# Projecting the output of two pairs of heads together in an eight-core attention kernel

### What is the reference?

```python
qkv = einsum('oc,bct->bot', qkv_w, xn) + qkv_b       # q, k, v: 64 channels for each of 8 heads
weight = softmax(einsum('bct,bcs->bts', q * scale, k * scale))
a = einsum('bts,bcs->bct', weight, v)                # attention times v
h = einsum('oc,bct->bot', proj_w, a) + proj_b        # output projection: sums over all heads
out = (x + h) / sqrt(2)                              # layer 1: out = x + h
```

### Which lines change?

The four output projections of the second pair (`HELD`, p = 1) are not scheduled by themselves. Their high and low parts stay in larger buffers `o_hi` and `o_lo` (six places in place of two), their weights in one of three buffers `w_o`. The projections of the third pair (`MERGED`, p = 2) then run twelve matmuls into one bank, six for each pair, and VectorE adds the result once. The second half of the second v goes from step 16 to 15, the second half of q of pair 2 from 18 to 17, the first half of k of pair 3 from 20 to 18, and the halves of q of pair 3 from 22 and 24 to 21 and 22. The scratch for dynamic DMA is made smaller.

```diff
+HELD, MERGED = 1, 2
...
             step = 8 * p + 2 * quarter + 5
-            for part in range(2):
+            for part in range(0 if p == HELD else 2):
                 if step + 2 + part < STEPS - 1:
                     items[step + 2 + part].append(("proj", p, quarter, part))
...
-                       (10, ("k", 2, 0)), (12, ("k", 2, 1)), (14, ("q", 2, 0)), (16, ("v", 1, 3)), (18, ("q", 2, 1)),
-                       (20, ("k", 3, 0)), (20, ("k", 3, 1)), (22, ("q", 3, 0)), (24, ("q", 3, 1))):
-
-        items[step].insert(0 if item in (("q", 2, 0), ("q", 2, 1), ("q", 3, 0)) else len(items[step]), item)
+                       (10, ("k", 2, 0)), (12, ("k", 2, 1)), (14, ("q", 2, 0)), (15, ("v", 1, 3)), (17, ("q", 2, 1)),
+                       (18, ("k", 3, 0)), (20, ("k", 3, 1)), (21, ("q", 3, 0)), (22, ("q", 3, 1))):
+
+        items[step].insert(0 if item == ("q", 2, 0) else len(items[step]), item)
...
-        wo = [sb(f"w_o{i}", [P, 2, KC, P], F32R) for i in range(2)]
+        wo = [sb(f"w_o{i}", [P, 2, KC, P], F32R) for i in range(3)]
...
-        o_hi = sb("o_hi", [P, 2, 256], F32R)
+        o_hi = sb("o_hi", [P, 6, 256], F32R)
...
-        o_lo = sb("o_lo", [P, 2, 256], F32R)
+        o_lo = sb("o_lo", [P, 6, 256], F32R)
...
-            return wo[pair % 2][:, part] if kind == "o" else wt[kind][:, part]
+            return wo[pair % PAIRS % 3][:, part] if kind == "o" else wt[kind][:, part]
+
+        def o_place(p, quarter):
+
+            return quarter if p == HELD else 4 + quarter % 2
...
                 _, p, quarter, part = key
+                pairs = (HELD, MERGED) if p == MERGED else (p,)
                 if quarter == 0 and part == 0:
 
-                    pe.wait_ge(w_ready["o"], 1).then_inc(w_ready["o"], -1)
-                if part == 0:
+                    pe.wait_ge(w_ready["o"], len(pairs)).then_inc(w_ready["o"], -len(pairs))
+                    pe.wait_ge(o_split, 4 * len(pairs) - 3).then_inc(o_split, 3 - 4 * len(pairs))
+                elif part == 0:
                     pe.wait_ge(o_split, 1).then_inc(o_split, -1)
                 out = start_small(layer, key)
+                terms = [(pair, wl, o) for pair in pairs for wl, o in ((HI, o_hi), (HI, o_lo), (LO, o_hi))]
                 for i in range(2):
-                    for n, (wl, o) in enumerate(((HI, o_hi), (HI, o_lo), (LO, o_hi))):
-                        last = nc.tensor.matmul(out[:, i * 256:(i + 1) * 256], wo[p % 2][:, wl, 2 * part + i, :], o[:, quarter % 2, :], start=n == 0, stop=n == 2)
+                    for n, (pair, wl, o) in enumerate(terms):
+                        last = nc.tensor.matmul(out[:, i * 256:(i + 1) * 256], w_tile("o", pair, wl)[:, 2 * part + i, :], o[:, o_place(pair, quarter), :],
+                                                start=n == 0, stop=n == len(terms) - 1)
                 last.then_inc(to_dve, 1)
...
-    nc = bacc.Bacc("TRN2", target_bir_lowering=False, num_devices=1)
+    nc = bacc.Bacc("TRN2", target_bir_lowering=False, num_devices=1, dynamic_dma_scratch_size=4096)
```

More of the change, by code:

```diff
@@ L483, in keep_o @@
                 act.sem_inc(pt_used, 1)
-                nc.scalar.activation(o_hi[:, quarter % 2, :], ps_m[n][:, 0:256], ACT.Identity, bias=bias_at(layer, p, 2))
+                nc.scalar.activation(o_hi[:, o_place(p, quarter), :], ps_m[n][:, 0:256], ACT.Identity, bias=bias_at(layer, p, 2))
                 own(nc.scalar.activation(o_sum[:, quarter % 2, :], ps_m[n][:, 0:256], ACT.Identity, bias=bias_at(layer, p, 2)))
@@ L784, in rest_w, with rest_o @@
                 pool.sem_inc(w_ready[kind], 1)
-            def rest_o(quarter):
+            def rest_o(p, quarter):
                 pool.wait_ge(o_out, 1).then_inc(o_out, -1)
-                nc.gpsimd.tensor_tensor(o_lo[:, quarter % 2, :], o_sum[:, quarter % 2, :], o_hi[:, quarter % 2, :].bitcast(F32), ALU.subtract).then_inc(o_split, 1)
+                nc.gpsimd.tensor_tensor(o_lo[:, o_place(p, quarter), :], o_sum[:, quarter % 2, :], o_hi[:, o_place(p, quarter), :].bitcast(F32), ALU.subtract).then_inc(o_split, 1)
             def inverse_root():
@@ L816, in _ @@
                         if key[0] == "pv":
-                            rest_o(key[2])
+                            rest_o(key[1], key[2])
                     for n, kind, pair, at in passes(layer):
```

### What does the profiler show before the change?

How to read it: one execution, slowest core, us unless ns; L and a number is a source line. 1 busy time by engine, 2 the same in 40 slices (tenths; PEclk the granted TensorE clock), 3 DMA queues, 4 the chain that set the end, 5 groups by cost and what they waited for, 6 DMA issues and landing times. The chain is left out here.

```text
span 484.0 us, 8495 instructions; the slowest of 8 cores (478.2 to 484.0 us)
## 1 busy us (share of the span) xinstructions
PE 449.7 (93%) x2756; PEld 293.8 (61%) x2756; DVE 368.4 (76%) x502; ACT 252.5 (52%) x437; POOL 214.4 (44%) x205
## 2 busy tenths in 40 slices
PE   0499999999999999889999999999999999988995
PEld 0377666666665665445877766666666666644584
DVE  3647776888888878888664777688888878888842
ACT  1626565555556545544642756555554655444464
POOL 1034455545545544643441545554554554345421
PEclk9999999999999999988999999999999999999899
DMA  8301789987898888889500078788888785787762
GB/s 197 109 0 20 153 166 194 219 200 166 179 206 190 189 172 203 175 197 206 132 1 2 22 179 196 177 205 197 188 199 182 172 196 129 163 187 164 177 177 101
DMA packets 30715, 76.08 MB, mean 157 GB/s; under 512 B 8656, under 2 KB 9680, under 8 KB 30672
## 3 DMA queue, kind: packets, MB, share of 16 engines
q1 hardware_dynamic: 26928, 68.73, 61.0%
q10 hardware_dynamic: 3744, 6.82, 8.1%
HBM read 10.51 MB, written 2.10 MB: 26 GB/s over the span
## 5 line engine op out<-in xcount | busy, mean ns | idle before, releaser
L773 POOL TENSOR_SCALAR probs<-probs,row_inv 128x1024 f32<-128x1024 f32 x120 | 134.8, 1123 | 201.5 <-POOLq L772 104.5
L576 DVE TENSOR_REDUCE neg_max<-ps_scores 128x1 f32<-128x1024 f32 x128 | 155.1, 1213 | 79.1 <-DVEq L575 78.5
L459 ACT ACTIVATE probs<-ps_scores,neg_max 128x1024 f32<-128x1024 f32 x120 | 134.2, 1118 | 132.4 <-ACTq L455 131.5
L592 DVE STREAM_TRANSPOSE probs_blocks<-probs 128x1024 f32<-128x1024 f32 x120 | 147.0, 1225 | 0.0
L349 PE MATMUL ps_scores<-k_heads,q_heads 64*128 64x512 f32 x512 | 132.0, 635 | 8.3 <-ACT probs L459 7.4
L380 PE MATMUL ps_small<-probs_t,v_pixels 128*64 128x256 f32 x1024 | 117.3, 382 | 0.8 <-PEq L289 0.8
L380 PEld LDWEIGHTS ps_small<-probs_t,v_pixels 128*64 128x64 f32 x1024 | 72.7, 137 | 36.1 <-issue 1.6
L349 PEld LDWEIGHTS ps_scores<-k_heads,q_heads 64*128 64x128 f32 x512 | 44.9, 189 | 58.8 <-issue 45.4
L395 PEld LDWEIGHTS ps_small<-o_hi,w_o 128*128 128x128 f32 x256 | 44.7, 193 | 37.8 <-issue 37.6
L395 PE MATMUL ps_small<-o_hi,w_o 128*128 128x256 f32 x256 | 62.3, 308 | 1.1 <-PEq L289 1.1
L317 PE MATMUL ps_small<-xs,w_k 128*128 128x512 f32 x192 | 49.1, 406 | 4.3 <-DVE xs L676 3.5
(11 more groups left out here) (63 smaller groups left out, 225.6 us busy)
## 6 DMA issues: line engine op xcount, KB each, us to landing
probs_t<-probs_blocks SPq DMA_DIRECT2D x480, 128.0 KB, 2.7
w_stage<-w ACTq DMA_DIRECT2D x26, 256.0 KB, 5.0
acc<-x SPq DMA_DIRECT2D x8, 256.0 KB, 6.2
probs_t<-w SPq DMA_DIRECT2D x4, 256.0 KB, 10.1
y<-acc SPq DMA_DIRECT2D x4, 256.0 KB, 2.1
y<-acc SPq DMA_DIRECT2D x8, 128.0 KB, 1.9
w_stage<-w SPq DMA_DIRECT2D x2, 256.0 KB, 10.1
per_partition<-pm SPq DMA_DIRECT2D x1, 20.0 KB, 7.1
```

Source lines behind the costliest of these rows:

```text
L459: nc.scalar.activation(probs_of(layer, u), ps_s[n % SLOTS][:], ACT.Exp, bias=neg_max[:, u % 2:u % 2 + 1], accum_out=row_sum[:, u % 2:u % 2 ...
L576: nc.vector.tensor_reduce(neg_max[:, u % 2:u % 2 + 1], ps_s[(2 * layer * STEPS + u) % SLOTS][:], AX_X, ALU.max, negate=True).then_inc(max_ ...
L592: done = nc.vector.transpose(blocks[g % 3][:, :, :, u % 2, u // 2 % 2, :].rearrange("p t c i -> p c t i"), probs_of(layer, u).rearrange("p ...
L773: nc.gpsimd.tensor_scalar(probs_of(layer, u), probs_of(layer, u), row_inv[:, u % 8:u % 8 + 1], 1.0, ALU.mult, ALU.mult).then_inc(probs_rea ...
```

### How fast was the old version?

| what | value |
|---|---|
| time, median of 3 runs (lowest to highest) | 485.61 us (485.43 to 486.17) |
| span of the profiled execution, slowest core (core 4) | 484.0 us |
| span of the other cores | 478.2 (core 5) to 481.9 us (core 1) |
| mean granted TensorE clock: core 4, core 1, core 5 | 0.983, 0.989, 0.999 |
| TensorE matmul busy | 449.7 us (93%) |
| VectorE busy | 368.4 us (76%) |
| ScalarE busy | 252.5 us (52%) |
| GpSimd busy | 214.4 us (44%) |
| VectorE additions of projections (L602) | 64 of 654 ns (median) |

### Faster or slower?

The kernel needs nearly the same time, 0.34% more.

The changed kernel takes 487.55 us (median of 9 runs) against 485.61 us (also of 9) of the kernel before; the two medians by themselves differ by 0.40%. The ratio is 1.0034, with a 95% interval of 1.0024 to 1.0045: slower by a third of a per cent.

A forecast was written before the change was run, and what follows sets the result against it. The prediction took TensorE to bound the kernel: 478.2 us plus 4.0 of waits (about 482), plus 3.2 for lowered clock (485.2), plus 1.6 for measured over profiled time, made 486.8 us, range 483.0 to 489.5.

The forecast's parts named there:

- TensorE bounds, VectorE's savings pay little: Around the change TensorE sets the pace; 16 fewer VectorE additions, 10.5 us in all, lie where VectorE waits for scores.
- A wait of about 2.7 us in step 16: Step 16, left with no projection or v part, gets a new TensorE wait of about 2.7 us a layer.
- Late waits of about 1.0 us in steps 24, 26 and 28: A twelve-matmul group of 1.7 us leaves about 1.0 us of each wait, against 1.85 us in steps 26 and 28 before.
- the added time at full clock: TensorE's waits go from 3.7 to 5.7 us a layer: +2.0 a layer, +4.0 us in all.
- the base of that sum: The 478.2 us at full clock to which the forecast added 4.0 us, giving about 482 us.
- The clock on the slowest core, 3.2 us kept of 5.8: The slowest core lost 5.8 us more to lowered clock before the change; 3.2 us of this was expected to remain.
- the forecast's strongest counter-case: If no wait lowers the clock on any core, 5.8 us go against the 4.0 added: 483.6 us.
- the 1.6 us added for the measured time over the profiled one: Added last to 485.2 us, because the measured time exceeds the profiled one by 1.6 us.
- the rival explanation: Twelve-matmul groups lengthen the late steps that also hold attention times v, and this alone makes the kernel slower; no chance given.

### Why was the prediction right, and where it was not?

The main cause of the measured 1.9 us (485.61 to 487.55) is the place of one v part. Moved from step 16 to step 15, while the merging takes the projection out of step 16 too, it leaves that step empty, and TensorE waits 2.75 us in each layer. With that part alone put back in step 16 the changed kernel took 478.27 us, 9.3 us less; the rest of the change, the other moved parts and the smaller scratch for DMA too, stood as it was.

- TensorE bounds, VectorE's savings pay little: right. VectorE's additions fell by 10.6 us, and its idle time before the row maxima rose by 9.8 us.
- A wait of about 2.7 us in step 16: right, 2.74 to 2.75 us on all eight cores in both layers. The chain that sets it is scores, maximum, exponential, next scores, one after the other, because the next scores need the slot in PSUM that the exponential frees. By the Trainium skill, Perfetto Trace Analysis, section Optimization Strategy, the same gap repeated on the engine that should be saturated can mean that SBUF or PSUM is short for the next tile; the trace agrees as far as the slot is what is waited for (2.74 to 2.75 us each time, released by the exponential). That a fourth slot would take the wait away was not tried.
- Late waits of about 1.0 us in steps 24, 26 and 28, in place of 1.85 in steps 26 and 28: right in kind, 1.13 to 1.14 us.
- The step that missed in size is the added time at full clock, +2.0 us a layer and +4.0 in all (478.2 + 4.0 was put down as about 482), with TensorE said to stand still only in steps 26 and 28 before and its work unchanged. On core 5, whose clock was not lowered in layer 0 by either kernel, the stretch from the scores in step 15 to the first k part of layer 1 took 117.44 us before (130.45 to 247.89) and 119.07 us after (130.22 to 249.29): +1.63, so about 3.3 us for two layers. The sum had left out waits that the change took away: 0.16 us twice before scores that need a new q part, and the wait in step 30, 0.26 us on this core. Counting them and the late waits as measured gives 6.16 - 4.27 = +1.89. The rest is in work that the forecast put at nothing: TensorE's busy time in the stretch fell by 0.34 us (111.84 to 111.50) and its whole idle time rose by 1.97 (5.60 to 7.57). So the +2.0 of waiting is right in total, but by misses that cancel: the three late waits are 0.4 us longer in sum than forecast, and the small waits of before are gone. Why the busy time fell, with no matmul removed, is open; the profile models the ends of matmuls.
- The wait in step 30 also makes the base of that sum a matter of the core. On the six cores with unslowed scores in layer 0 the stretch took 117.28 to 118.96 us before, nearly all of the difference being this wait (0 to 1.77 us); after, it took 119.07 to 119.08 on the four such cores. The forecast started from the fastest core.
- The clock on the slowest core, 3.2 us kept of 5.8: right in size, though it was an estimate with no sum behind it. The forecast expected shorter late waits to spare a part; they spared all (no scores behind them were slowed), and the new wait alone made the loss. On core 7 of the changed kernel, which shows lowered clock in both layers, the same stretch of layer 0 took 120.70 us (131.08 to 251.78), 1.63 us more than on core 5; twice that is 3.3 us. With the wait filled by twelve matmuls whose result is thrown away, the granted clock stayed at 1.00 there, the cores' spans came together at 481.1 to 482.2 us, and the kernel took 484.21 us. This is also close to the forecast's strongest counter-case, 483.6 us if no wait lowered the clock.
- That the total came so near, 486.8 forecast and 487.55 measured, is in part luck. The added time at full clock was 0.7 us too high, the clock's share 0.1 to 0.3 us too low (485.0 - 478.2 - 3.3 = 3.5 on the slowest core), and the 1.6 us added for the measured time over the profiled one were 1.8 in the profiled run, which at 486.76 us was the fastest of the nine.
- That the merging itself makes the late steps longer was the rival explanation. Two late steps did go from 11.15 to 11.88 us at full clock, but as a whole the merging gains: with all v, q and k parts left where they were, the merging alone took 479.43 us, 1.3% faster than the kernel before. In the kernel before, moving that one v part early and nothing else cost 3.5 us (488.95 against 485.41 us).

The change held a gain of about 7 us (485.41 to 478.27 us with the v part left in step 16), and gave back all of it and 1.9 us more in one step. Most of that gain is the clock: the slowest core's span fell from 484.0 to 476.2 us, the fastest core's from 478.2 to 475.5 us. In the kernel before, the stretch of layer 0 took 120.39 us on the slowest core, whose scores were slowed, and 117.28 us on core 7 at full clock, neither with a wait in step 30. With the v part in step 16 no scores behind a wait were slowed on any core, and the stretch took 116.28 us on core 5.

### What carries over to other kernels?

Where an engine that bounds the kernel has to wait at fixed places for a chain over other engines, movable work is worth most in exactly those places: 3 us of work in an empty step cost 0.24 us, and the same work beside a full step cost all of its time and left a wait behind. So after moving or merging parts, count for every step what still stands between one link and the next; an average of busy time shows nothing of it (93% before and 92% after). And on a program whose time is that of the slowest of eight cores, a wait costs its own length plus what the clock takes behind it, on whichever core is caught.

### What did the runs show of the hardware?

How often a short wait of TensorE lowers its clock could be counted over the eight cores of the profiled runs, by scores that take over 2.05 us in place of 1.99. After the waits of 1.13 us in the changed kernel none of 48 was slowed. After the waits of 1.85 us in the kernel before, 10 of 32 were (2.53 to 3.68 us). After the waits of 2.75 us in the changed kernel, 12 of 16 were (3.15 to 3.64 us). In the kernel before with only the v part moved early, waits of 1.85 us were followed by slowed scores in 22 of 48 cases. The same wait at the same place was followed by the lower clock, 1.2 GHz, on one core and not on the next. This, and a wait before attention times v in step 30 that was nothing on one core and 1.77 us on another, is what the traces show behind spans of 478.2 to 484.0 us with the same program. In the three kernels without waits over 1.14 us before scores none of the scores behind the waits were slowed, and two of the three ended all cores within about 1 us of each other. The Trainium skill, TensorE: Matmul & The Clock Gate, section What's actually happening, puts it so: "the default state is throttled, and activity releases the throttle"; the traces agree in so far as on the slowest core of the changed kernel the granted clock was 0.83 over the 10 us around the wait and 1.00 in the next 10 us.

The clock also fell once without a wait. In the kernel with the merging alone, cores 4 and 5 had a granted clock of 0.81 from 290 to 300 us while TensorE was busy throughout, and their scores there took 2.38 to 2.39 us in place of 1.99; the other six cores kept 1.00. What lowered it is open. It made these two the slowest cores of that run, at 478.2 and 478.1 us.
